# Queries and keys turned by fp32r matmuls with a rounded identity instead of transposes

### What does this kernel compute?

```python
q = (query @ Wq.T).reshape(B, T, H, D).transpose(0, 2, 1, 3)   # H = 16 heads, D = 8
k = (key @ Wk.T).reshape(B, T, H, D).transpose(0, 2, 1, 3)
att = jnp.einsum('bhqd,bhkd->bhqk', q, k) * scale
att = jax.nn.softmax(att, axis=-1)
y = jnp.einsum('bhqk,bhkd->bhqd', att, v)
```

### Which lines change?

Each transpose becomes an ordinary matmul of the same data, read as fp32r, with a copy of the identity rounded to fp32r. That copy is written by VectorE at the start, and TensorE waits for it before the first turn.

```diff
+        ident_r = sb("ident_r", [128, 128], F32R)
...
+        ident_ready = sem("ident_ready")
...
+                        if layer == 0 and isinstance(g, int) and g + s == 0:
+                            pe.wait_ge(ident_ready, 1)
                         for w, ready in ((0, L.q_ps), (1, L.k_ps)):
                             for t in range(TILES):
-                                i = nc.tensor.transpose(bank[SIDE[w]][:, t * S:(t + 1) * S],
-                                                        QK4[:, s, w, 4 * t:4 * t + 4].rearrange("p h a d -> p (h a d)"), ident[:])
+                                i = nc.tensor.matmul(bank[SIDE[w]][:, t * S:(t + 1) * S],
+                                                     QK4[:, s, w, 4 * t:4 * t + 4].rearrange("p h a d -> p (h a d)").bitcast(F32R),
+                                                     ident_r[:], start=True, stop=True)
                             i.then_inc(ready, 1)
...
             dve.wait_ge(fills, 2)
             dve.wait_ge(const_in, 32)
+            V_.tensor_copy(ident_r[:], ident[:]).then_inc(ident_ready, 1)
             V_.tensor_copy(sel[:], rows_of[:].unsqueeze(2).broadcast_to([128, H, 128])).then_inc(selectors, 1)
```

### What does the profiler show before the change?

How to read it: one execution, slowest core, us unless ns; L and a number is a source line. 1 busy time by engine, 2 the same in 40 slices (tenths; PEclk the granted TensorE clock), 3 DMA queues, 4 the chain that set the end, 5 groups by cost and what they waited for, 6 DMA issues and landing times.

```text
span 579.6 us, 10979 instructions
## 1 busy us (share of the span) xinstructions
PE 477.7 (82%) x3850; PEld 385.9 (67%) x3850; DVE 424.9 (73%) x1150; ACT 298.9 (52%) x693; POOL 144.6 (25%) x135
## 2 busy tenths in 40 slices
PE   1699989899598886695996996899678988999687
PEld 1377767667476765474774775777577777887676
DVE  7486765666965888878778778787488898884644
ACT  1566866767642223654654664675445726538230
POOL 5100100000620031233033033010262633634500
PEclk9889999999787978597897897899888999999898
DMA  6400000000000000000000000000000000000000
GB/s 197 165 2 20 1 17 4 2 18 0 1 1 2 1 14 6 0 2 19 1 2 19 3 0 0 0 1 1 2 1 0 1 2 18 2 2 17 1 17 21
DMA packets 6090, 8.41 MB, mean 15 GB/s; under 512 B 2081, under 2 KB 3745, under 8 KB 5921
## 3 DMA queue, kind: packets, MB, share of 16 engines
q1 hardware_dynamic: 6048, 7.87, 4.1%
HBM read 6.82 MB, written 1.05 MB: 14 GB/s over the span
## 4 chain that ended last, share of the span: by engine, by line
PE 42%; DVE 31%; issue 15%; ACT 6%; POOL 4%; DVEq 0%; POOLq 0%; ACTq 0%
PE bank L699 5%; PE bank L671 4%; PE bank L710 4%; PE bank L867 4%; PE bank L686 3%; DVE negm L1260 3%; DVE XH L1143 3%; PE bank L696 3%; PE bank L719 2%; DVE TH L1556 2%; DVE QK L1154 2%; PE bank L811 2%; PE bank L813 2%; PE bank L812 2%; DVE wide L1440 2%
## 5 line engine op out<-in xcount | busy, mean ns | idle before, releaser
L1260 DVE TENSOR_REDUCE negm<-bank 128x4 bf16<-128x512 f32 x128 | 87.3, 687 | 26.9 <-PE bank L686 25.6
L970 ACT ACTIVATE P<-bank 128x512 f32<-128x512 f32 x128 | 76.6, 598 | 57.9 <-PE bank L699 54.9
L699 PE MATMUL bank<-QT,KD 128*128 128x128 f32 x512 | 85.8, 292 | 0.0
L686 PE MATMUL bank<-KD,QT 128*128 128x512 f32 x128 | 68.1, 538 | 18.4 <-DVE QT L1170 11.1
L699 PEld LDWEIGHTS bank<-QT,KD 128*128 128x128 f32 x512 | 71.0, 201 | 0.0
L710 PE MATMUL bank<-P,V 128*32 128x128 f32 x1024 | 56.1, 292 | 0.4
L696 PE MATMUL bank<-MT,sel 128*128 128x128 bf16 x512 | 52.5, 227 | 0.0
L671 PE MATMUL bank<-ident,QK 128*128 128x128 f32 x256 | 43.6, 327 | 10.3 <-issue 5.0
L811 PE MATMUL bank<-wqkv_hi,QK 128*128 128x384 f32 x128 | 48.8, 381 | 3.5 <-DVE wide L1438 3.1
L671 PEld LDWEIGHTS bank<-ident,QK 128*128 128x128 f32 x256 | 37.2, 172 | 13.9 <-DVE QK L1154 7.2
L812 PE MATMUL bank<-wqkv_lo,QK 128*128 128x384 f32 x128 | 45.5, 355 | 0.0
(11 more groups left out here) (196 smaller groups left out, 1034.4 us busy)
## 6 DMA issues: line engine op xcount, KB each, us to landing
CT<-ctx_dram SPq DMA_DIRECT2D x8, 256.0 KB, 3.1
wide<-wqkv_dram SPq DMA_DIRECT2D x1, 1536.0 KB, 6.6
X<-x_dram SPq DMA_DIRECT2D x4, 256.0 KB, 5.3
out_dram<-X SPq DMA_DIRECT2D x4, 256.0 KB, 2.0
wmo<-wmo_dram SPq DMA_DIRECT2D x1, 512.0 KB, 7.0
wkv<-wkv_dram SPq DMA_DIRECT2D x2, 128.0 KB, 3.2
w_int<-wg_dram SPq DMA_DIRECT2D x1, 192.0 KB, 5.4
w_int<-wu_dram SPq DMA_DIRECT2D x1, 192.0 KB, 5.1
```

Of the source, the lines that this page charges most:

```text
L686: nc.tensor.matmul(bank[S_BANK[n % 2]][:], QT[:, s, t, :], KD[:, s, t].rearrange("p j k -> p (j k)"), start=True, stop=True).then_inc(L.s_ ...
L699: i = nc.tensor.matmul(dst[:, j * S:(j + 1) * S], KD[:, s, t, j, :], QT[:, s, t, :], start=False, stop=True, skip_group_check=True)
L970: nc.scalar.activation(P[:, n % PRING, :], bank[ST_BANK[n % 2]][:], ACT.Exp, scale=SCORE_SCALE)\
L1260: V_.tensor_reduce(negm[:, s, 4 * t:4 * t + 4], bank[S_BANK[n % 2]][:].rearrange("p (j k) -> p j k", j=4), AX, ALU.max, negate=True).then_ ...
```

### How long did it take before?

| what | before |
|---|---|
| median of 3 executions | 578.44 us (577.69 to 581.54) |
| the profiled execution | 581.42 us, its span 579.6 us |
| mean granted TensorE clock | 0.906 |
| TensorE matmuls busy | 477.7 us, 82% of the span |
| VectorE busy | 424.9 us, 73% |
| ScalarE busy | 298.9 us, 52% |
| shares of the chain that ended last | PE 42%, DVE 31%, issue 15%, ACT 6%, POOL 4% |

### What was predicted before the run?

TensorE was taken to bound the attention turns often but not always, with VectorE ending many waits. Path cost of 1.5 to 2.4 us and a 0.2 us copy were summed to about +1.5 us; predicted 579.0 us, range 574.5 to 583.5.

### What happened to the run time?

New time over old: 1.067, so slower.

The kernel got slower: 622.54 us at the median of four executions (617.49 to 635.33), against 578.17 us before (577.69 to 581.54). The ratio is 1.067, 95% interval 1.060 to 1.074. It counts the two executions of 617.49 and 617.54 us; the other two, 627.54 and 635.33 us, had a still lower mean clock (0.823 and 0.811) and are left out of it. The profiled one took 617.49 us, its span 615.7 us at a mean granted clock of 0.844, before 0.906.

A forecast was written before the change was run, and what follows sets the result against it.

The forecast's parts named there:

- dearer products: In the two attention layers' 256 turning products, each was to cost 0.006 us more, 1.5 us in all.
- later first weight loads: In the attention layers, each of 64 series of eight products was to start about 0.05 us later, 3.2 us more.
- on the path: In the attention layers, a third to a half of the added TensorE time was to count, 1.5 to 2.4 us.
- 0.2 us for the copy of the identity: At the start, the extra rounding of the identity on VectorE, one 128x128 copy, was estimated at 0.2 us.
- 64 series of eight: The forecast's count of turning-product series in the attention layers, each starting about 0.05 us later, 3.2 us more.
- The sum of 1.5 us: The forecast's total for the whole kernel, written as about +1.5 us.
- the other side: In the second attention's middle groups, first turns at clock 0.50 might get a higher clock earlier; gain 0 to 2 us likelier.
- 8 us at most: Strongest clock case: four 4 us stretches of busy TensorE in the second attention take 2 us each, giving 570.5 us.
- the chance of 0.13 for a slower kernel: For the whole kernel, the forecast's chance of being slower by over 1%: 0.13.

### Why was the prediction wrong?

Forecast were 579.0 us (574.5 to 583.5), most likely within 1% of before; measured were 622.54 us at the median, a ratio of 1.067.

**The main cause** is TensorE's granted clock. With ordinary fp32r products of 128 columns in place of the fp32 transposes it stays at the half level (1.2 GHz) for some 192 us of the run instead of 109, in stretches of 20 us and more in which TensorE is never idle, and every product that falls into them runs at half speed. That it is the clock, and not the cost of the new products, is shown by the same products with a moving identity of 256 columns in three of every four: strictly more work, an equally long turn at the half clock (1.71 us for both; a turn is the eight products that bring the queries and keys of one sequence onto the partitions), but a full clock at least 4 us earlier in the first attention, a mean clock of 0.904 instead of 0.844, and 584.5 us instead of 617.5 to 635.3.

**What the change does to a turn: small, as forecast.** The forecast took 1.5 us for dearer products and 3.2 us for later first weight loads, and put 1.5 to 2.4 us of that on the path. With its 0.2 us for the copy of the identity that adds up to 1.7 to 2.6 us, and not to the 1.5 us that it wrote down. (It also counted 64 series of eight; there are 32 of eight, or 64 of four.) The traces show, for a turn of eight at the full clock, 0.79 to 0.85 us before and 0.91 to 0.95 after, and 1.56 to 1.62 against 1.60 to 1.77 us at the half clock. Over 32 turns that is some 4 to 6 us. The sum of 1.5 us stood for everything, though, and the measured 36 us of span lie mostly outside it.

**The clock: the step that failed, in its sign.** The forecast did name the clock as the other side, but only in one direction: "If transposes hardly count as activity for the clock and ordinary products do, it would rise earlier", worth a gain of 0 to 2 us, 8 us at most. The runs showed the reverse. At three group starts in the second attention the clock was at half for about 10 us each with fp32 transposes, and for 27, 27 and 17 us with the products. The case that the clock might rise later had no price; the chance of 0.13 for a slower kernel stood there without a mechanism. It would have been the largest term of all: at 0.906 a mean clock can fall much further than it can rise.

The Trainium skill, in "TensorE: Matmul & The Clock Gate", part 4, has it that the transpose mode does not engage the full clock because it does not count as busy in the same way. This case speaks against that for fp32: with the transposes the mean clock was 0.906, with ordinary fp32r products in their place 0.844, and with transposes and products together again 0.906.

**It is not the transpose mode alone.** With the mode back but fp32r operands the kernel took 587.8 us with the first attention at a clock of 0.86 (0.93 before), although its turns are the shortest of all (0.97 to 1.13 us at the half clock). So the mode is not enough. With the mode off and plain fp32 operands the mean clock was 0.921, no lower than before, and the time 606.0 us, because each product is then two. So the mode is not needed. For equal fp32r operands it did make a difference, 587.8 us with it and 617.5 to 635.3 without; as those turns are also shorter, how much of this is the mode itself is not shown. The change swapped type and mode at once, and the loss belongs to the pair: an ordinary product, in fp32r, 128 columns wide.

**It is not a shift of phase or the extra copy.** With the change in the first attention alone the kernel took 590.4 us; the second attention kept its 181 us and its clock of 0.86, though it started 9 us later. The copy of the identity and its wait stood in the kernels of 584.5 and 587.8 us too.

**The width is a matter of degree.** With 128, 192 and 256 columns the time was 1.067, 1.033 and 1.009 times that of before.

"Perfetto Trace Analysis", in its section "Transposes", advises in the Trainium skill to keep logical transposes as transposes and not as standard matmuls. The 6.7% agree with the advice; the reason it gives, that arithmetic is skipped, is at most a small part of the time lost here, 4 to 6 us of 36.

Left open is why an ordinary product of 128 fp32r columns does so little for the clock while it takes as long at the half clock as one of 256. The runs tell the forms apart, and nothing in them looks inside.

### What carries over to other kernels?

Where the profile shows a granted clock well under 1.00 in a stretch that TensorE bounds, a swap of one form of product for another has two prices: its own duration, and what it does to the clock of everything around it. The second was many times the first here (some 30 of the 36 us, against 4 to 6) and has no row in the kernel before, so give it a chance in both directions. When a profile after shows untouched lines of TensorE slower by a share like that of the changed ones, compare the granted clock before anything else; and a try with a wider moving operand, which here cost nothing at the half clock and about 0.05 us a turn at the full one, tells the clock from the work in one run.

### What was not expected of the hardware?

- At the half clock, eight fp32r products of mostly 256 columns took 1.71 us to the next instruction, and eight of 128 columns took 1.71 us too: the narrow form saved nothing there.
- Eight fp32r transposes took 0.97 to 1.13 us at the half clock, eight fp32 transposes of the same data 1.56 to 1.62 us; the fastest matmul record was 225 ns against 272 ns, the fastest weight load 137 against 138 ns.
- The clock stayed at 1.2 GHz through 18 us in which TensorE was busy 18.00 us. A full busy row does not promise the full clock.
- Added work made the changed kernel faster twice: 33 us with wider products, and 7 us with 256 transposes whose results are overwritten, both against the 617.5 us of the changed kernel.
